# One transformer layer on one core: value weights folded into the output weights, values spread by on-chip transfers, softmax weights divided ahead of the weighing, patches and attention interleaved

## The chip, the cores and the metric

The kernel runs on one core of one Trainium2 chip. Its engines are TensorE (matrix products and transpositions, written to PSUM), VectorE, ScalarE and GpSimd (element-wise work; GpSimd reads and writes SBUF only) and SyncE, which here only issues DMA transfers. Each engine runs its own instructions in the order in which they are written, and waits on semaphores that others raise. The metric is the device time of one execution in microseconds; the median of the runs counts.

## What is computed

Sixteen pictures of 3x96x96 become 38 rows of 256 numbers each (36 patches, a class token and a second token ahead of them), 608 rows in all. One layer follows: causal attention with 16 heads of 16 columns, then a mixture of 8 experts, in which each expert takes the 10 rows of each picture that it scores highest.

```python
h = concat([cls_tok, concat([class_token, patches @ W_lin.T + b_lin]) + position_embeddings])
x = layernorm(h).reshape(b, 38, 16, 16)
q, k, v = x @ Wq.T * 256**-0.25, x @ Wk.T * 256**-0.25, x @ Wv.T      # the same 16x16 weights for every head
h = h + (softmax(causal(q @ k.T)) @ v).reshape(b, 38, 256) @ Wu.T + bu
x = layernorm(h)
scores = softmax(x @ router_w.T)                # 8 per row
gate, sel = top_k(scores.T, 10)                 # per picture and expert
y = gelu(x[sel] @ w1 + b1) @ w2 + b2
out = h.at[sel].add(y * gate)
```

## The kernel before

Rows are tiled in six groups of three pictures (114 rows; the last group has one picture, 38 rows), and attention runs over eight pairs of pictures. Everything is float32 except two small constants. All engines' orders are written out by hand in `tower`, one block for each engine, and nothing else decides what runs when; one semaphore stands for each kind of result.

The patches of a group are six accumulating matmuls (`patches`). VectorE adds position rows and takes statistics (`norm_stats`), ScalarE gives a first inverse root (`first_rstd`), VectorE refines it and normalises (`norm_apply`, whose last step `normalise` writes `xn`). TensorE transposes the group (`transpose_rows`), ScalarE copies it to `xnT` and, for the first norm, also writes `xn3`, in which each picture's rows stand three times. For two groups at a time (a unit) TensorE projects q and k; `spread_k` on VectorE writes four copies of k, each masked to one head in four, so that one matmul of 64x64 gives four heads' scores.

For a pair p, `scores` puts a causal mask and the products of 16 heads into two banks of PSUM; VectorE takes the maxima and subtracts them (`subtract_max`), ScalarE takes exponentials (`weights`, in `pr`). TensorE transposes `pr` three heads at a time (`transpose_weights`), ScalarE copies that to `pT` (`take_pT`). `values` projects a pair's values three times over, `take_v` keeps one head in three of them and a column of ones in `vb`. `weigh_values` then gives 16 columns and the sum of the weights for each head, VectorE divides by that sum (`weight_sums`, `divide_y`), and TensorE transposes the result back (`transpose_y`, copied to `yT`). `attention_out` multiplies a group's `yT` by the output weights; VectorE adds the residual (`add_rows`, with `hb`, to which GpSimd has added the bias), and the second norm follows.

The router's products of three groups (`route`) stand side by side in one bank. VectorE and ScalarE make their softmax (`router_max` to `router_divide`), `spread_router` puts each picture's and expert's scores in a row, VectorE picks the ten best (`best_eight` to `spread_slots`, which writes `lall`), `slots_back` and `select` make selection matrices and `gather` collects the tokens of a group. Groups 0 to 2 are set 0, and the first expert's matmuls (`chunk1`, `tokT` by `w1s`) start on set 0 when its tokens are copied. Set 1 is routed under these matmuls. Ten filler matmuls (`keep_warm`) stand between the last pairs. SP issues all weights at the start, as far as the four buffers of each kind go.

In TensorE's order a step for pair p holds its scores, the weighing of pair p - 1, the transposition of its own weights, and pieces of the norms and the router. All six groups' patches stand ahead of pair 0's scores.

## Time and profile before

| | before |
|---|---|
| median of 3 runs | 171.76 us (171.17 to 172.31) |
| span of the profiled execution | 170.2 us |
| TensorE busy in the span | 158.2 us (93%) |
| VectorE, ScalarE, GpSimd busy | 77.3, 62.3, 10.6 us |
| first expert matmul starts | 76.79 us |

Times in the views are microseconds from the start of the span. A busy TensorE is not TensorE at its peak, since its matmuls overlap: a group's cost on the engine is the time from its start to the next group's start. For VectorE, too, the next instruction may start shortly before the last one's end. A row of the timeline gives start, duration from the first start to the last end, engine, line, operation, what it writes and reads, its count, and in brackets how long the engine stood idle before it and what ended that.

### The profile page before, as it was taken

How to read it: one execution, taken by the hardware profiler on the slowest of the kernel's cores; microseconds unless marked ns; L12 is line 12 of the kernel's file. 1: busy time of each engine (PE TensorE's matmuls, PEld its weight loads, DVE VectorE, ACT ScalarE, POOL GpSimd, SP SyncE). 2: the span in 40 equal slices, each digit the busy share in tenths (PEclk: the TensorE clock that was granted, in tenths of full speed). 3: DMA queues.
4: the chain of work that ended last, by engine and by line, in shares of the span. 5: the costliest groups of instructions: out<-in, count | busy, mean ns of one | idle time of the engine just before them, and what ended most of it. 6: DMA issues, size and time to landing. Idle time of an engine off the chain costs nothing.

```text
span 170.2 us, 3344 instructions
## 1 busy us (share of the span) xinstructions
PE 158.2 (93%) x1320; PEld 139.9 (82%) x1320; DVE 77.3 (45%) x278; ACT 62.3 (37%) x171; POOL 10.6 (6%) x23
## 2 busy tenths in 40 slices
PE   6799999899978989999799999999999999999970
PEld 4688877687867777789689999999998899999940
DVE  0038788966979788876740111101035320202250
ACT  1102473465553445057147233333413125150030
POOL 3143111000000000120300000000000000000000
PEclk9999999999999999999999999999999999999998
DMA  5999999500000000000000558393924000000012
GB/s 153 405 381 428 429 422 420 248 4 0 6 0 4 0 4 2 0 0 4 0 0 0 200 166 377 98 399 83 410 64 187 0 0 0 4 0 0 0 60 90
DMA packets 5551, 21.47 MB, mean 126 GB/s; under 512 B 960, under 2 KB 2208, under 8 KB 3488
## 3 DMA queue, kind: packets, MB, share of 16 engines
q1 hardware_dynamic: 4672, 20.02, 30.3%
q10 hardware_dynamic: 864, 1.25, 2.3%
q8 instruction: 10, 0.16, 0.4%
q14 instruction: 5, 0.04, 0.1%
HBM read 20.64 MB, written 0.62 MB: 125 GB/s over the span
## 4 chain that ended last, share of the span: by engine, by line
PE 79%; DVE 12%; DMA 2%; ACT 2%; issue 2%
PE bank L837 79%; DVE pr L515 2%; DMA wls<-wl_dram 2%; DVE mx L508 2%; DVE stat L443 1%; DVE ys L538 1%; DVE km L502 1%; ACT pr L327 1%; DVE h L437 1%; DVE mv L448 0%; DVE rs L532 0%; DVE ve L453 0%; ACT pT L311 0%; ACT kf L303 0%; DVE lall L657 0%
## 5 line engine op out<-in xcount | busy, mean ns | idle before, releaser
L403 ACT ACTIVATE km<-bank,b1s 128x160 f32<-128x160 f32 (+2 forms) x72 | 26.9, 379 | 42.5 <-PE bank L837 38.3
L837 PE MATMUL bank<-tokT,w1s 128*128 128x160 f32 (+2 forms) x288 | 40.4, 294 | 0.0
L837 PEld LDWEIGHTS bank<-tokT,w1s 128*128 128x128 f32 x288 | 38.3, 190 | 0.2
L837 PE MATMUL bank<-km,w2s 128*128 128x160 f32 x256 | 36.1, 300 | 0.0
L837 PEld LDWEIGHTS bank<-km,w2s 128*128 128x128 f32 x256 | 35.1, 190 | 0.5 <-issue 0.4
L805 DVE TENSOR_SCALAR xps<-bank,b2s 128x150 f32<-128x150 f32 x16 | 6.0, 373 | 56.7 <-PE bank L837 56.7
L837 PE MATMUL bank<-wls,xps 128*114 128x256 f32 (+1 forms) x72 | 18.1, 410 | 1.0 <-DMA wls<-wl_dram 1.0
L837 PEld LDWEIGHTS bank<-wls,xps 128*114 128x114 f32 (+1 forms) x72 | 12.9, 185 | 5.5 <-DMA xps<-xp_dram 1.7
L327 ACT ACTIVATE pr<-pr 128x608 f32<-128x608 f32 x8 | 5.7, 710 | 10.9 <-DVE pr L515 10.9
L272 ACT ACTIVATE lnv<-ve 114x1 f32<-114x1 f32 (+1 forms) x12 | 2.4, 202 | 18.1 <-DVE ve L453 18.0
L837 PE MATMUL bank<-bds,shared 128*114 128x128 f32 x64 | 8.9, 282 | 0.0
L508 DVE TENSOR_REDUCE mx<-bank 128x8 f32<-128x304 f32 x16 | 6.8, 465 | 3.8 <-PE bank L837 3.8
L837 PEld LDWEIGHTS bank<-vb,pT 114*64 114x64 f32 x192 | 6.3, 137 | 1.9 <-ACT pT L314 1.2
L837 PEld LDWEIGHTS bank<-bds,shared 128*114 128x114 f32 x64 | 7.4, 178 | 0.3 <-issue 0.2
L837 PE MATMUL bank<-vb,pT 114*64 114x51 f32 (+1 forms) x192 | 7.0, 222 | 0.4 <-ACT pT L314 0.4
L432 DVE TENSOR_TENSOR h<-bank,add_a 114x256 f32<-114x256 f32 (+1 forms) x6 | 2.5, 420 | 10.5 <-PE bank L837 10.5
L837 PE MATMUL bank<-const,pr 128*114 128x128 f32 x48 | 6.7, 275 | 0.4 <-ACT pr L327 0.2
L515 DVE TENSOR_TENSOR pr<-bank,mx 128x304 f32<-128x304 f32 x16 | 6.7, 462 | 0.0
L837 PE MATMUL bank<-wls,pT 120*114 120x256 f32 (+1 forms) x24 | 6.6, 385 | 0.0
L252 POOL TENSOR_TENSOR shared<-shared,sc 114x240 f32<-114x240 f32 (+1 forms) x6 | 3.1, 542 | 54.1 <-DVE shared L666 54.1
L837 PE MATMUL bank<-wus,yT 128*114 128x256 f32 (+1 forms) x24 | 6.3, 387 | 0.0
L837 PEld LDWEIGHTS bank<-const,pr 128*114 128x114 f32 x48 | 5.3, 135 | 1.1 <-ACT pr L327 1.1
(92 smaller groups left out, 182.2 us busy)
## 6 DMA issues: line engine op xcount, KB each, us to landing
w1s<-w_dram SPq DMA_DIRECT2D x8, 1024.0 KB, 8.1
w2s<-w_dram SPq DMA_DIRECT2D x8, 1024.0 KB, 8.0
xps<-xp_dram SPq DMA_DIRECT2D x4, 342.0 KB, 7.7
wls<-wl_dram SPq DMA_DIRECT2D x3, 256.0 KB, 4.7
out_dram<-hb SPq DMA_DIRECT2D x5, 114.0 KB
xps<-xp_dram ACTq DMA_DIRECT2D x1, 342.0 KB, 4.1
const<-consts_dram ACTq DMA_DIRECT2D x1, 303.5 KB, 6.4
wus<-wu_dram SPq DMA_DIRECT2D x1, 256.0 KB, 8.1
```

The costliest lines, as they stand in the source:

```text
L252: nc.gpsimd.tensor_tensor(selg[0:rows(g), g, 0:E * n].rearrange("p (e s) -> p e s", e=E), sel[0:rows(g), g, 0:E * n].rearrange("p (e s) -> ...
L272: nc.scalar.activation(lnv[0:n, g:g + 1], ve[0:n, g:g + 1], ACT.Ln).then_inc(ln_done, 1)
L327: nc.scalar.activation(pr[:, p % 2, 0:HEADS, :], pr[:, p % 2, 0:HEADS, :], ACT.Exp).then_inc(exp_done, 1)
L403: nc.scalar.activation(gT[:, e % 2, c, a:b], bank[F1_BANK[i % 4]][:, 0:b - a], ACT.Gelu, bias=b1s[:, e * NH + c:e * NH + c + 1]).then_inc( ...
L432: nc.vector.tensor_tensor(h[0:n, g, :], bank[PATCH_BANK[g]][0:n, 0:D], add_a[0:n, :], ALU.add).then_inc(h_done, 1)
L437: nc.vector.tensor_tensor(h[0:n, g, :], bank[O_BANK[g]][0:n, 0:D], hb[0:n, g, :], ALU.add).then_inc(h_done, 1)
L443: nc.vector.bn_stats(stat[0:n, g, :], h[0:n, g, :]).then_inc(stats_done, 1)
L502: nc.vector.tensor_scalar(km[:, :, m, t0:t0 + n], kf[:, u % 2, :, 0:n], const[:, C_KM + m:C_KM + m + 1], None, ALU.mult).then_inc(km_done, 1)
L508: nc.vector.tensor_reduce(mx[:, p % 2, 8 * f:8 * f + 8], bank[S_BANK[f]][:, 0:8 * S].rearrange("p (h t) -> p h t", h=8), AX.X, ALU.max).th ...
L515: last = nc.vector.tensor_tensor(pr[:, p % 2, 8 * f:8 * f + 8, :], bank[S_BANK[f]][:, 0:8 * S].rearrange("p (h t) -> p h t", h=8), mx[:, p ...
L805: nc.vector.tensor_scalar(yeT[:, c, e // 4, 0:4 * full].rearrange("p (g e s) -> p g e s", g=G - 1, e=4)[:, :, e % 4, :], bank[F2_BANK[c]][ ...
L837: return nc.tensor.matmul(out_, lhsT, rhs, start=start, stop=stop, **kw)
```

## The change

Seven things change together.

1. The value projection is gone. `fold_values` multiplies the value weights into the output weights once (`wc`), and `attention_out` uses `wc`; the attention weights are applied to the normalised rows themselves. `take_v` and `xn3` go with it.
2. `vz` holds for each picture a block of 76 rows: the rows of heads 0 to 7 in the upper 38 and of heads 8 to 15 in the lower 38, zeros elsewhere, so that one matmul weighs two heads. SP fills it from `xn` by transfers within SBUF, six for a group of three pictures, two for the last: 32 in all, of 38 partitions by 512 bytes. GpSimd zeroes `vz` first. SP's later weights are issued between these transfers.
3. The weights are divided by their sums before they are weighed: VectorE sums them and takes reciprocals, GpSimd multiplies all 608 by a broadcast factor (`divide_weights`). The division of the outputs, their transposition and its copy from three places go: `weigh_values` writes `yT`'s layout itself, with 16 matmuls of 32 columns of weights. `transpose_weights` becomes 16 transpositions of 38 by 76.
4. The two maxima and the two subtractions of a pair become one instruction each, over both banks. ScalarE's two copies to `pT` become one.
5. q and k are projected for group 0 alone, group 1 alone, then groups 2 and 3, and 4 and 5. The masked copies of k are read from PSUM directly; for the first two units VectorE and ScalarE make two each, later ScalarE makes all four.
6. The router's products go to the bank of the transposed rows, and ScalarE copies them out (`take_logits`).
7. Patches of later groups stand between the steps of the first pairs. A weighing comes two steps after its pair's scores, and a transposition one step after. Two of the ten filler matmuls are left. In `kernel` the weights are laid out anew on the host.

```diff
-UNITS = G // 2
+UNITS = ((0,), (1,), (2, 3), (4, 5))
...
+            def values(g):
+                if g == 0:
+                    sp.wait_ge(vz_ready, 1)
+                sp.wait_ge(xn_done, g + 1)
+                for f in range(2):
+                    for b in range(pics(g)):
+                        sp.dma_start(vz[S * f:S * f + S, GB * g + b, f, :],
+                                     xn[S * b:S * b + S, g, 128 * f:128 * f + 128]).then_inc(in_v[g], 16)
...
+            values(0)
+            values(1)
+            weights1(0)
+            values(2)
+            weights2(0)
+            values(3)
+            weights1(1)
+            values(4)
+            values(5)
+            weights2(1)
...
+            def divide_weights(p):
+                pool.wait_ge(wrec_done, p + 1)
+                weights = pr[:, p % 2, :, :, :].rearrange("p t f i -> p (t f) i")
+                nc.gpsimd.tensor_tensor(weights, weights, wrec[:, p % 2, :].unsqueeze(2).to_broadcast([128, HEADS, S]),
+                                        ALU.mult).then_inc(norm_done, 1)
...
+                for m in range(KM_DVE if u < 2 else 0, 4):
+                    nc.scalar.activation(km[:, :, m, t0:t0 + n],
+                                         bank[K_BANK[u]][:, 0:2 * n].rearrange("p (c t) -> p c t", c=2),
+                                         ACT.Copy, scale=const[:, C_KM + m:C_KM + m + 1]).then_inc(km_act, 1)
...
+            def take_wc():
+                act.wait_ge(wc_ps, 1)
+                nc.scalar.activation(wc[:].rearrange("p k d -> p (k d)"), bank[Y_BANK][:, 0:2 * D],
+                                     ACT.Copy).then_inc(wc_done, 1)
...
+                nc.scalar.activation(
+                    pT[0:2 * S, p % 2, :, :], psum[0:2 * S, PT0:PT0 + 2, 0:DOUBLES * S], ACT.Copy).then_inc(pt_done, 1)
...
+            def take_logits(g):
+                act.wait_ge(logit_ps, g + 1)
+                nc.scalar.activation(lg[0:GT, g, :], bank[T_BANK[1][g]][0:GT, LOGIT_COL:LOGIT_COL + E],
+                                     ACT.Copy).then_inc(lg_done, 1)
...
+                nc.vector.tensor_reduce(mx[:, p % 2, :].rearrange("p (f h) -> p f h", f=2), scores_ps, AX.X,
+                                        ALU.max).then_inc(mx_done, 1)
...
+                dve.wait_ge(mx_done, p + 1)
+                nc.vector.tensor_tensor(
+                    pr[:, p % 2, :, :, :].rearrange("p (f m) c i -> p f (m c) i", f=2), scores_ps,
+                    mx[:, p % 2, :].rearrange("p (f h) -> p f h", f=2).unsqueeze(3).to_broadcast([128, 2, 8, S]),
+                    ALU.subtract).then_inc(sub_done, 1)
...
+            def weight_sums(p):
+                dve.wait_ge(exp_done, p + 1)
+                nc.vector.tensor_reduce(wsum[:, p % 2, :], pr[:, p % 2, :, :, :].rearrange("p t f i -> p (t f) i"),
+                                        AX.X, ALU.add).then_inc(wsum_done, 1)
...
+            def weight_factors(p):
+                dve.wait_ge(wsum_done, p + 1)
...
+                    dve.wait_ge(norm_done, p - 1)
+                nc.vector.reciprocal(wrec[:, p % 2, :], wsum[:, p % 2, :]).then_inc(wrec_done, 1)
...
+            def fold_values():
+
+                pe.wait_ge(in_bd, 16)
+                pe.wait_ge(in_wu, 16)
+                for k in range(2):
+                    last = mm(bank[Y_BANK][:, k * D:k * D + D], bds[:, 2, :], wus[:, k, :])
+                last.then_inc(wc_ps, 1)
...
+                pe.wait_ge(norm_done, p + 1)
+                if p >= 1:
...
+                for t in range(DOUBLES):
+                    for b in range(2):
+                        r = slice(64 * b, 64 * b + S)
+                        last = mm(bank[PT0 + b][0:2 * S, S * t:S * t + S], pr[r, p % 2, t, :, :], ident[r, r],
+                                  is_transpose=True)
+                last.then_inc(pt_ps, 1)
+
+            def weigh_values(p):
+                pe.wait_ge(pt_done, p + 1)
+                for g in {2 * p // GB, (2 * p + 1) // GB}:
+                    pe.wait_ge(in_v[g], 32 * pics(g))
...
+                for k in range(2):
...
+                        for t in range(4):
+                            j = 4 * k + t
+                            last = mm(bank[Y_BANK][32 * t:32 * t + 32, (2 * k + b) * S:(2 * k + b + 1) * S],
+                                      vz[0:2 * S, 2 * p + b, :, :].rearrange("p f (o t) -> p t (f o)", t=8)[:, j, :],
+                                      pT[0:2 * S, p % 2, b, S * j:S * j + S])
...
+            bd[i * HC:(i + 1) * HC, w, i * HC:(i + 1) * HC] = a(m) if w == 2 else a(m).T
+    bd[:, 0:2, :] = bd[:, 0:2, :].reshape(8, HC, 2, 128).transpose(1, 0, 2, 3).reshape(128, 2, 128)
+    wu = a(L0_attn_Wu).T.reshape(2, 2, 4, HC, D).transpose(2, 0, 3, 1, 4).reshape(128, 2, D)
```

What the order of the last steps was and is shows at three places. TensorE, from the scores of the last pair on. Before (`km,qT` are its scores, `vb,pT` a weighing, `const,pr` transposed weights, `const,ys` transposed outputs, `const` alone a filler, `const,zr` the spread router, `wus,yT` an output projection, `rws,xnT` a router product):

```order
L837 MATMUL bank<-km,qT 64x152 x8
L837 MATMUL bank<-rws,xnT 114x8 x2
L837 MATMUL bank<-vb,pT 64x51 x10
L837 MATMUL bank<-vb,pT 64x17 x2
L837 MATMUL bank<-wus,yT 114x256 x2
L837 MATMUL bank<-const,pr 114x128 x6
L837 MATMUL bank<-const,ys 128x128 x2
L837 MATMUL bank<-const 128x128 x2
L837 MATMUL bank<-const,zr 72x38 x3
L837 MATMUL bank<-vb,pT 64x51 x10
L837 MATMUL bank<-vb,pT 64x17 x2
L837 MATMUL bank<-const 128x128 x4
```

And now, from the same scores on (`pT,vz` is a weighing, `wc,yT` an output projection, `const,xn` transposed rows):

```order
L913 MATMUL psum<-km,qT 64x4x38 x8
L913 MATMUL psum<-pT,vz 32x38 x16
L913 MATMUL psum<-rws,xnT 114x8 x2
L913 MATMUL psum<-const,pr 76x38 x16
L913 MATMUL psum<-wc,yT 114x256 x2
L913 MATMUL psum<-const,xn 128x114 x2
L913 MATMUL psum<-pT,vz 32x38 x16
L913 MATMUL psum<-rws,xnT 114x8 x2
L913 MATMUL psum<-const,pr 76x38 x16
L913 MATMUL psum<-const 128x128 x2
L913 MATMUL psum<-const,zr 72x38 x3
```

Between pair 7's scores and the transposition of its weights there stood a router product, a weighing and a projection; now two weighings, two router products, pair 6's transposition, a projection and a group's transposed rows stand there. The spread router still comes between pair 7's transposition and its weighing.

ScalarE at the same place. Before (`pr` is pair 7's exponential, `lex` the router's, `pT` the copies of transposed weights, `lnv` and `r` a first inverse root):

```order
L327 ACTIVATE pr<-pr 128x608
L332 ACTIVATE lex<-lsh 114x24
L311 ACTIVATE pT<-bank 114x512
L314 ACTIVATE pT<-bank 114x256
L320 ACTIVATE yT<-bank 128x2x76
L272 ACTIVATE lnv<-ve 114x1
L274 ACTIVATE r<-lnv 114x1
L320 ACTIVATE yT<-bank 128x2x76
```

And now (`lg` is a copied router product):

```order
L328 ACTIVATE lnv<-ve 114x1
L330 ACTIVATE r<-lnv 114x1
L376 ACTIVATE yT<-psum 128x2x76
L382 ACTIVATE lg<-psum 114x8
L371 ACTIVATE pT<-psum 76x608
L392 ACTIVATE lex<-lsh 114x24
L376 ACTIVATE yT<-psum 128x2x76
```

The router's exponential stood ahead of pair 7's copy to `pT`, and stands behind it now.

VectorE, from the router's softmax of set 0 to the first instruction of its selection (`MAX`). Before (`ys` is pair 7's or 6's divided output, `rsum`, `rrec`, `zr` and `sc` the softmax, `h<-bank,hb` the residual addition of group 3):

```order
L563 TENSOR_TENSOR lsh<-bank,rmax 114x24
L538 TENSOR_TENSOR ys<-bank,rs 128x256
L570 TENSOR_REDUCE rsum<-lex 114x3
L437 TENSOR_TENSOR h<-bank,hb 114x256
L575 RECIPROCAL rrec<-rsum 114x3
L443 BN_STATS stat<-h 114x6
L591 SCALAR_TENSOR_TENSOR zr<-lex,rrec,const 114x24 x3
L448 BN_AGGR mv<-stat 114x2
L580 TENSOR_TENSOR sc<-lex,rrec 114x24
L604 MAX top<-bank 72x8
```

And now (`xn` is group 3's normalisation; `h<-psum,hb`, just ahead of `MAX`, is the residual addition of group 4):

```order
L622 TENSOR_TENSOR lsh<-lg,rmax 114x24
L547 TENSOR_SCALAR nt<-nt 114x1
L552 TENSOR_TENSOR rstd<-r,nt 114x1
L565 TENSOR_SCALAR xn<-h,mv,rstd 114x256
L629 TENSOR_REDUCE rsum<-lex 114x3
L634 RECIPROCAL rrec<-rsum 114x3
L650 SCALAR_TENSOR_TENSOR zr<-lex,rrec,const 114x24 x3
L639 TENSOR_TENSOR sc<-lex,rrec 114x24
L519 TENSOR_TENSOR h<-psum,hb 114x256
L663 MAX top<-psum 72x8
```

The addition that stands last ahead of the selection was group 3's and is group 4's now, and group 4's projection needs pair 7.

## Rows read from the trace of the kernel before

**Rows 1.** The page's first line: span and instructions.

```profile
span 170.2 us, 3344 instructions
```

**Rows 2.** Busy time (instructions) by stretch: TensorE, its weight loads, VectorE, ScalarE, GpSimd; clock.

```profile
25.90:62.20 36.30, 33.15 (x462) 27.42 (x461) 29.47 (x87) 17.68 (x48) 0.72 (x1) 1.00 0.19 76
62.20:76.80 14.60, 14.41 (x134) 11.92 (x134) 12.15 (x57) 5.64 (x19) 1.72 (x3) 1.00 0.01 2
...
165.00:170.00 5.00, 0.00 (x0) 0.00 (x0) 0.23 (x1) 0.00 (x0) 0.00 (x0) 0.92 0.31 100
```

**Rows 3.** Timeline of TensorE: the fourth group's patches, and the first two projections.

```profile
14.94 2.75 PE L837 MATMUL bank<-wls,xps 128*114 128x256 f32 x12
...
20.32 1.70 PE L837 MATMUL bank<-xnT,bds 128*128 128x228 f32 x8
```

**Rows 4.** Timeline of TensorE in a late pair's step.

```profile
55.48 1.03 PE L837 MATMUL bank<-wus,yT 128*114 128x256 f32 x4
56.44 0.32 PE L837 MATMUL bank<-constb 38*64 38x304 bf16 x4
...
57.21 0.88 PE L837 MATMUL bank<-vb,pT 114*64 114x51 f32 x24
58.02 0.56 PE L837 MATMUL bank<-rws,xnT 128*114 128x8 f32 x4
58.44 1.11 PE L837 MATMUL bank<-bds,shared 128*114 128x128 f32 x8
60.03 0.44 PE L837 MATMUL bank<-const,ys 128*128 128x128 f32 x2 [0.49 <-DVE ys L538]
60.31 0.82 PE L837 MATMUL bank<-const,pr 128*114 128x128 f32 x6
```

**Rows 5.** Timeline of VectorE in the same step.

```profile
56.54 0.42 DVE L437 TENSOR_TENSOR h<-bank,hb 114x256 f32<-114x256 f32 x1 [0.78 <-PE bank L837]
...
57.75 0.84 DVE L508 TENSOR_REDUCE mx<-bank 128x8 f32<-128x304 f32 x2
58.51 0.84 DVE L515 TENSOR_TENSOR pr<-bank,mx 128x304 f32<-128x304 f32 x2
59.28 0.24 DVE L532 RECIPROCAL rs<-bank 128x16 f32<-128x16 f32 x1
...
59.90 0.21 DVE L459 SCALAR_TENSOR_TENSOR nt<-r,ve 114x1 f32<-114x1 f32 x1
...
60.85 0.68 DVE L525 TENSOR_TENSOR vb<-bank,const 114x512 f32<-114x512 f32 x1
```

**Rows 6.** Groups of GpSimd by shape: busy us, mean ns of one, idle before.

```profile
L246 POOL TENSOR_TENSOR hb<-h,bus 114x256 f32<-114x256 f32 x5 | 3.6, 727 | 8.8 <-DVE h L432 7.3 <-DMA bus<-bu_dram 1.5
L252 POOL TENSOR_TENSOR shared<-shared,sc 114x240 f32<-114x240 f32 x5 | 2.9, 587 | 54.1 <-DVE shared L666 54.1
...
L252 POOL TENSOR_TENSOR shared<-shared,sc 38x80 f32<-38x80 f32 x1 | 0.3, 315 | 0.0
```

**Rows 7.** Groups of ScalarE by shape.

```profile
L327 ACT ACTIVATE pr<-pr 128x608 f32<-128x608 f32 x8 | 5.7, 710 | 10.9 <-DVE pr L515 10.9
L311 ACT ACTIVATE pT<-bank 114x512 f32<-114x512 f32 x8 | 4.8, 596 | 1.5 <-PE bank L837 1.5
...
L320 ACT ACTIVATE yT<-bank 128x152 f32<-128x152 f32 x8 | 2.4, 299 | 2.9 <-PE bank L837 2.9
```

**Rows 8.** Timelines of VectorE and TensorE: pair 7's maximum, the selection, the experts' start.

```profile
62.26 0.85 DVE L508 TENSOR_REDUCE mx<-bank 128x8 f32<-128x304 f32 x2 [0.72 <-PE bank L837]
...
66.86 0.20 DVE L604 MAX8 top<-bank 72x8 f32<-72x38 f32 x1 [0.51 <-PE bank L837]
...
69.43 0.51 DVE L657 TENSOR_TENSOR lall<-slot,const 72x342 bf16<-72x342 f32 x1
...
76.79 1.99 PE L837 MATMUL bank<-tokT,w1s 128*128 128x90 f32 x16
```

**Rows 9.** Timeline of SP's queue: five issues of patches.

```profile
2.15 2.70 SPq L212 DMA_DIRECT2D xps<-xp_dram  x5
```

More of the change, by code:

```diff
@@ L58, in unit_rows, with unit_of, km_act_count @@
 def unit_rows(u):
-    return min(2 * GT, TOK - 2 * GT * u)
+    return sum(rows(g) for g in UNITS[u])
+def unit_of(p):
+    g = (2 * p + 1) // GB
+    return next(u for u, gs in enumerate(UNITS) if g in gs)
+def km_act_count(u):
+    return sum(4 - (KM_DVE if v < 2 else 0) for v in range(u + 1))
 def pair_needs(g):
@@ L223, in _ @@
                 sp.dma_start(w2s[:, e % NBUF, :, :], w2[e, :, :, :]).then_inc(in_w2[e % NBUF], 16)
+            values(0)
[8 more added lines that the diff above has]
+            weights2(1)
+            for e in range(2, E):
+                weights1(e)
+                weights2(e)
             for g in range(G):
@@ L247, in _ @@
                                         ALU.add).then_inc(hb_done, 1)
+            def divide_weights(p):
[3 more added lines that the diff above has]
+                                        ALU.mult).then_inc(norm_done, 1)
+            residual(0)
+            residual(1)
+            residual(2)
+            divide_weights(0)
+            residual(3)
+            divide_weights(1)
+            residual(4)
+            divide_weights(2)
+            residual(5)
+            for p in range(3, PAIRS):
+                divide_weights(p)
             for g in range(G):
@@ L511, in subtract_max @@
                 if p >= 2:
                     dve.wait_ge(pt_ps, p - 1)
-                for f in range(2):
-                    dve.wait_ge(mx_done, 2 * p + f + 1)
-                    last = nc.vector.tensor_tensor(
-                        pr[:, p % 2, 8 * f:8 * f + 8, :],
-                        bank[S_BANK[f]][:, 0:8 * S].rearrange("p (h t) -> p h t", h=8),
-                        mx[:, p % 2, 8 * f:8 * f + 8].unsqueeze(2).to_broadcast([128, 8, S]), ALU.subtract)
-                last.then_inc(sub_done, 1)
@@ L725, in _ @@
-            subtract_max(7)
+            weight_sums(3)
+            weight_factors(3)
+            subtract_max(4)
+            weight_sums(4)
+            add_rows(0, 1)
+            weight_factors(4)
+            row_stats(0, 1)
+            mean_var(0, 1)
+            var_eps(0, 1)
+            subtract_max(5)
+            norm_apply(0, 1)
+            weight_sums(5)
+            add_rows(1, 1)
+            weight_factors(5)
+            row_stats(1, 1)
+            mean_var(1, 1)
+            var_eps(1, 1)
@@ L963, in weigh_values @@
-                last.then_inc(pv_ps, 1)
-            def transpose_y(p):
-                pe.wait_ge(y_done, p + 1)
-                for c in range(2):
-                    last = mm(bank[Y_BANK][:, c * 128:c * 128 + 128], ys[:, p % 2, 8 * c:8 * c + 8, :], ident,
-                              is_transpose=True)
-                last.then_inc(yt_ps, 1)
+                        for t in range(4):
[3 more added lines that the diff above has]
+                                      pT[0:2 * S, p % 2, b, S * j:S * j + S])
@@ L1093, in _ @@
             patches(1)
-            patches(2)
+            patches(2, range(0, 2))
             transpose_rows(0, 0)
-            patches(3)
-            transpose_rows(1, 0)
-            patches(4)
+            patches(2, range(2, 4))
             project_q(0)
             project_k(0)
-            transpose_rows(2, 0)
-            transpose_rows(3, 0)
-            values(0)
-            patches(5)
+            patches(2, range(4, 6))
+            transpose_rows(1, 0)
             scores(0)
-            values(1)
+            patches(3, range(0, 2))
@@ L1108, in _ @@
             project_q(1)
             project_k(1)
+            patches(3, range(2, 6))
+            transpose_rows(2, 0)
+            scores(1)
+            patches(4, range(0, 3))
             transpose_weights(0)
-            scores(1)
+            fold_values()
+            patches(4, range(3, 6))
+            transpose_rows(3, 0)
+            project_q(2)
+            project_k(2)
+            scores(2)
+            patches(5, range(0, 3))
             weigh_values(0)
-            values(2)
+            transpose_weights(1)
@@ L1142, in _ @@
-            scores(7)
+            transpose_weights(2)
+            project_q(3)
+            project_k(3)
+            scores(4)
+            weigh_values(2)
+            attention_out(0)
+            transpose_weights(3)
+            scores(5)
+            weigh_values(3)
+            attention_out(1)
+            transpose_weights(4)
+            transpose_rows(0, 1)
+            scores(6)
+            weigh_values(4)
+            route(0)
+            transpose_weights(5)
+            transpose_rows(1, 1)
@@ L1233, in shape_constants @@
         c[:, C_KM + m] = 0.25 * ((p % 64) // HC == m)
-    for i in range(HEADS):
-        c[:, C_M3 + i] = p // S == i % 3
     for b in range(GB):
```

535 lines of the change are left out of this document (246 added, 289 removed).

## Prediction

> **What bounds the kernel now.** The span is 170.2 us [rows 1]; the three runs have a median of 171.76, so some 1.6 us lie around a span, and the sum below is made against 170.2. I read the page first, then the stretches, then TensorE's and VectorE's order of time for one pair. The stretches [rows 2] show TensorE busy for 33.15 of 36.3 us in the pairs and 14.41 of 14.6 us in the end of attention, where VectorE is close behind (12.15). After 76.79, where the first expert matmul starts [rows 8], the experts take the last 93.4 us; the change leaves that work and its order as they are. So what counts is when that first expert matmul starts.
>
> One late pair takes 5.8 us now; rows 4 and 5 show one. TensorE [rows 4], start to start: scores 0.77, weighing 0.81, router 0.42, values about 1.1 and then a wait of 0.49 for VectorE, transposed outputs 0.28, transposed weights 0.7, transposed rows 0.25, output projection 0.96: 5.8 together. VectorE [rows 5]: first half of a normalisation 1.21 (h to mx), maximum 0.76, subtraction 0.77, division 0.62, second half 0.95, masked values 0.68. Both are near full, and each waits once for the other.
>
> **What comes off TensorE.** Values: 1.1 x 8, of which 0.97 is start to start, so 7.8 us. Transposed outputs: 0.28 x 8 = 2.2. Eight of ten filler matmuls, at the 0.28 of two such, or more: 1.1 at least. Added once: the folded weights, two matmuls of 256 columns, like one projection, 0.9.
>
> **New shapes on TensorE**, which no row shows. Weighing becomes 16 matmuls of 32 columns of weights in place of 12 of 64. The row has 24 entries (two for each matmul) in 0.81, 0.034 each with two halves of the array side by side [rows 4]; 32 entries at that are 1.1 us (upper end), and with four quarters side by side and half the weight columns 0.45 (lower end). I take 0.55, since the row is bound by its weight columns. Transposing becomes 16 of 38x76 in place of 6 of 128x114, which take 0.113 each; at that 1.8 us (upper end), with 76 of 114 columns and two halves side by side 0.6 (lower end). I take 0.7, nearest to the row of two halves side by side. So a pair of TensorE work falls from 2.8 to 1.3 us, and the engine alone could save over 11 us. It is not alone.
>
> **VectorE.** Masked values (0.68) and output division (0.62) go; 12 key masks become 4. A sum over 608 weights comes: two halves of a maximum are 0.76 [rows 5], so 0.75, and a reciprocal 0.2. A late pair is then 1.5 (maximum, subtraction) + 0.95 + 0.75 + 1.21 + 0.2 = 4.6 us against 5.8. **ScalarE** gains key masks and loses copies; one copy of 608 for pT lies between 0.60 (512) and 0.71 (608) [rows 7]: 0.68. **GpSimd** gets the division of 608. Its multiplication with a broadcast operand took 587 ns for 240 and 315 for 80, 1.7 ns an element: 1.21 us; its addition of 256 took 727 [rows 6], which gives with the same 0.18 of fixed cost 2.1 ns and 1.48. I take 1.4; the bounds are 1.2 and 1.75, the upper one if the 2.1 is met by 0.3 of waiting.
>
> **The schedule, laid out by these durations**, every engine in its own order: a reader of TensorE's result starts 0.15 to 0.2 us after the next group could (a group's duration against the next start in rows 4), any other 0.05 after what it waits for.
> Start: three groups of patches end at 14.7 in both (the fourth group begins at 14.94, after one pair of transpositions, [rows 3]). In the new order two pairs of transpositions (0.2 each), the first two projections (of 228 columns they take 1.70 [rows 3]; of 114, 0.9) and a wait of 1.1 for VectorE's second normalisation come among them: pair 0's scores start at 17.2 and are read at 18.1, eight us before now.
> Pair 0 to 1, 4.8: VectorE's 1.5 + 0.95, the key masks on VectorE and ScalarE (0.7 each, one behind the other since they read one bank), then scores 0.92: read at 22.9.
> Pair 1 to 2, 8.1, TensorE: patches 1.3, a wait of 0.7 for the first division, transposition 0.7, folding 0.9, patches 1.3, rows 0.2 with 0.45 for their copy, two projections 1.5, scores 0.92: 31.0.
> Pair 2 to 3: 1.3 + 0.55 + 0.7 + 1.3 + 0.2 + 0.92 = 5.0: 35.8; VectorE reaches it at 36.3, after the last patches' statistics.
> Pair 3 to 4, 5.5, a chain: 1.5 + 0.95 on VectorE, transposed rows and their wait, 0.7 of transposition, two projections 1.0, scores 0.92: 41.8.
> Pairs 4 to 5 and 5 to 6, 4.4 and 4.5, VectorE's own work: its maxima start at 46.2 and 50.7.
> Pair 6 to 7, 5.3: its 1.5 + 1.0 end in the rows that TensorE transposes (0.3) before it projects (0.96); VectorE waits for that, then has 1.4 of work left. Pair 7's maximum starts at 56.0; now it starts at 62.26 [rows 8]: 6.3 us are won.
>
> **The end of attention gives them back.** From that maximum to the first expert matmul it is 14.5 us now. The new chain: maximum and subtraction 1.5, the normalisation put ahead of the sum 0.95, sum 0.75, residual addition 0.45, reciprocal 0.2: 3.85. GpSimd 1.4, transposing 0.9 to its reader, pT 0.68. Then the router's exponential, which ScalarE now has behind pT (ahead of it before): 0.15, and its sum, reciprocal and three products: 0.95. The spread router matmul 0.6, with weighing behind it 0.75; yT 0.3 [rows 7]; projection 1.07. That is 10.7, and only then VectorE's addition of group 4 runs, which is queued ahead of the eight best, so they wait though the spread router was ready 2.1 us earlier. Now they start at 66.86 and the slots end at 69.43 + 0.51 = 69.94: 3.1 [rows 8]. With two additions (0.34 each) and two sets of statistics among them instead of a division, 4.0. From the slots on it is 6.85 now; the new order has fewer fillers and rows there, but both token copies queue on ScalarE behind the last logits: 6.1. Sum 10.7 + 4.0 + 6.1 = 20.8: the first expert matmul at 56.0 + 20.8 = 76.8, against 76.79. What is queued behind the late addition is VectorE's whole routing and with it every gather; TensorE stands idle for 2.9 us there.
>
> The 32 transfers of values cost no time by this: SP issues one in 0.54 us (five in 2.70 [rows 9]), so the first six are out by 16 and are read at 32, those of the last groups by 40 and are read at 59. They hold back expert weights on SP, the last of the first eight until 42; the first use is at 76.8.
>
> **The rivals.**
> *Faster: TensorE stays the bound.* If VectorE's and GpSimd's links are shorter than rows of other shapes say, or run under TensorE's work, the removed 11 us count in part. For it: TensorE is busiest in rows 2. Against it: VectorE's 4.6 a pair come from its own rows. Whole, the expert matmul starts near 65 and the run takes 160; half of the way 166; the small pieces at their lower ends alone (0.2 of GpSimd four times, 0.1 of each shape) give only 1.3 us: 170.5. It decides for faster once the last chain is under 19 us. Chance 0.27.
> *Slower: the small pieces at their upper ends.* GpSimd 1.75, transposing 1.4 to 1.8, weighing 1.1 lie on the path twice before pair 3, once in pair 4 and once in the end: 1.0 + 1.3 + 0.7 + 1.6 = 4.6: 176.4. It decides from about 0.4 us too much at each of these places. For it: the shapes stand in no row. Chance 0.22.
> *Slower: the clock.* The granted clock is 1.00, the 2.4 GHz level, in the pairs and the end of attention, and 0.92 in the last 5 us, when TensorE is idle [rows 2]. The new order leaves it idle for 2.7 us ahead of the last patches' rows, 2.9 ahead of the slots, and drops fillers. If it fell there, the 4 us of matmuls between slots and experts, and the first of the experts, would take up to twice as long: 176. The Trainium skill ("TensorE: Matmul & The Clock Gate", Part 4 and "Why this matters for your kernels") says that an idle TensorE is throttled to half its clock and that transpositions do not count as busy as matmuls do; by that the stretch from pair 6 on, full of transpositions, is where it would fall. The trace agrees on the fall when idle; whether transpositions count no row here shows. Chance 0.07.
> *Slower: values land late.* All share SP's queue with the 1 MB weights, which stand ahead of later ones. The first weighing waits only if a transfer lands over 15 us after its issue; two us late at pairs 6 and 7 give 174. Chance 0.04.
> *The change does little*, since its gain is given back: that is the forecast.
>
> **How the numbers follow.** Likeliest: no change, 170.2 + 1.6 = 171.8 us, chance 0.40 for within 1% (170.0 to 173.5, about what a measurement of this kernel can tell from none). Its own range is 170 to 173.5. Faster 0.27; slower 0.22 + 0.07 + 0.04 = 0.33. The range reaches to the upper ends, 176, and half way into the faster case, 166.5.
>
> **What would show it.** Right: pair 0's scores near 17, pair 7's maximum near 56, GpSimd multiplications of 1.2 to 1.5, 16 weighing matmuls in 0.5 to 0.6 and 16 transpositions in 0.7; in the end, VectorE idle before a residual addition near 66 to 67 and eight best right after it; TensorE idle for lall near 68 to 71; first expert matmul near 77. Wrong: eight best that start with the spread router, pair 7 before 54 or after 58, a granted clock under 1.00 before 165, a weighing that waits for a transfer.

## Result and profile of the changed kernel

The changed kernel takes 185.16 us (median of 4 runs, 183.66 to 186.48) against 171.85 us for the kernel before on the same chip: 1.072 times as long, 95% interval 1.067 to 1.077. The forecast was 171.8 us and a range up to 176, so it was wrong by 13.4 us. The profiled execution took 183.66 us, with a span of 181.7 us against 170.2 [rows 1]. Executions of one kernel can differ by the clock that they are granted (full_clock, below: 170.8 to 172.5 us at a mean clock of 0.996 to 0.998, and three more at 174.2, 175.3 and 184.6 with 0.987, 0.977 and 0.910); the ratios leave such ones out.

The page of the changed kernel, first line and two of its rows of 40 slices (tenths of busy time for TensorE; tenths of full speed for the clock that it was granted):

```profile
span 181.7 us, 3472 instructions
...
PE   6797899949599869696999999999999999999980
...
PEclk9999999978955975555558999999999999999996
```

The clock row is what is new: 5 is the 1.2 GHz level. Before, it was 1.00 in the pairs and in the end of attention [rows 2]. The same by stretches, cut where the granted clock changed (columns as in rows 2):

```profile
17.60:38.80 21.20, 17.50 (x220) 12.74 (x219) 17.22 (x45) 11.00 (x27) 5.67 (x6) 1.00 0.51 171
38.90:42.20 3.30, 3.30 (x34) 2.90 (x36) 0.59 (x2) 1.61 (x4) 1.21 (x1) 0.50 0.42 108
42.30:49.10 6.80, 5.72 (x140) 4.06 (x133) 5.11 (x11) 3.51 (x11) 1.21 (x1) 1.00 1.02 422
49.20:59.30 10.10, 8.75 (x133) 6.33 (x133) 7.48 (x22) 4.36 (x12) 2.42 (x2) 0.50 0.49 205
59.40:66.10 6.70, 4.60 (x82) 3.52 (x82) 5.42 (x24) 3.47 (x11) 1.21 (x1) 1.00 0.00 0
66.20:96.80 30.60, 27.53 (x133) 22.30 (x134) 13.42 (x63) 7.46 (x24) 3.17 (x6) 0.50 0.00 1
97.00:175.00 78.00, 77.85 (x566) 75.30 (x566) 15.16 (x55) 26.57 (x71) 0.00 (x0) 1.00 0.29 109
```

TensorE ran at half speed for 44 us in three stretches, the longest from 66 to 97: the end of attention and the first experts. What it did before each fall stands in its timeline (start, duration, instruction; in brackets the idle time before it and what ended that):

```profile
38.70 0.33 PE L913 MATMUL psum<-const,xn 38*128 38x38 f32 x2 [2.65 <-DVE xn L565]
...
49.99 0.64 PE L913 MATMUL psum<-const,xn 114*128 114x114 f32 x2 [1.47 <-DVE xn L565]
...
63.83 0.50 PE L913 MATMUL psum<-const,pr 38*76 38x38 f32 x16 [0.91 <-POOL pr L290]
...
66.21 0.94 PE L913 MATMUL psum<-const,zr 114*72 114x38 f32 x6 [1.25 <-DVE zr L650]
```

It stood idle for 2.65 us, for 1.47, and for 0.91 and 1.25 us, waiting for normalised rows, for GpSimd's division and for the router's softmax. Each fall comes during such a wait or just behind it. Now the end of attention, the lines that answer to rows 8:

```profile
58.66 0.79 DVE L593 TENSOR_REDUCE mx<-psum 128x16 f32<-128x608 f32 x1 [0.16 <-PE psum L913]
...
68.33 3.88 PE L913 MATMUL psum<-wc,yT 128*114 128x256 f32 x8
...
70.39 0.42 DVE L519 TENSOR_TENSOR h<-psum,hb 114x256 f32<-114x256 f32 x1 [4.14 <-PE psum L913]
...
70.73 0.19 DVE L663 MAX8 top<-psum 72x8 f32<-72x38 f32 x1
...
73.92 0.50 DVE L716 TENSOR_TENSOR lall<-slot,const 72x342 bf16<-72x342 f32 x1
...
74.48 0.45 PE L913 MATMUL psum<-constb,lall 72*114 72x8 bf16 x3 [1.40 <-DVE lall L716]
...
83.91 3.69 PE L913 MATMUL psum<-tokT,w1s 128*128 128x90 f32 x16 [1.40 <-ACT tokT L397]
```

Pair 7's maximum comes at 58.66 (forecast 56.0, before 62.26), the first expert matmul at 83.91 (forecast 76.8, before 76.79 [rows 8]). The first 16 expert matmuls take 3.69 us in place of 1.99 [rows 8].

### The profile page after: what moved, and what is told of

It is laid out like the page before. It is cut to its first block, busy times and chain, and to the rows that moved or that the text cites. A ratio compares the mean times of both kernels' runs of the same rounds, so it can differ in the third digit from the quotient of the medians.

```text
span 181.7 us, 3472 instructions
## 1 busy us (share of the span) xinstructions
PE 161.1 (89%) x1380; PEld 138.3 (76%) x1380; DVE 73.2 (40%) x246; ACT 62.6 (34%) x168; POOL 23.2 (13%) x30
## 4 chain that ended last, share of the span: by engine, by line
PE 74%; DVE 13%; DMA 4%; issue 2%; ACT 2%; SPq 1%; POOL 1%; DVEq 0%; ACTq 0%
PE psum L913 74%; DMA xps<-xp_dram 4%; DVE pr L598 3%; DVE mx L593 3%; DVE xn L565 2%; DVE km L587 1%; DVE nt L541 1%; DVE h L519 1%; SPq L223 1%; POOL pr L290 1%; DVE rstd L552 1%; DVE stat L525 1%; DVE nt L547 1%; ACT tokT L397 1%; ACT km L358 0%
## 5 line engine op out<-in xcount | busy, mean ns | idle before, releaser
L913 PE MATMUL psum<-tokT,w1s 128*128 128x160 f32 (+2 forms) x288 | 43.8, 311 | 1.4 <-ACT tokT L397 1.4
L913 PEld LDWEIGHTS psum<-tokT,w1s 128*128 128x128 f32 x288 | 41.6, 206 | 1.7 <-issue 1.5
L485 ACT ACTIVATE km<-psum,b1s 128x160 f32<-128x160 f32 (+2 forms) x72 | 27.0, 378 | 45.7 <-PE psum L913 41.8
L913 PE MATMUL psum<-km,w2s 128*128 128x160 f32 x256 | 36.1, 300 | 0.0
L913 PEld LDWEIGHTS psum<-km,w2s 128*128 128x128 f32 x256 | 35.1, 190 | 0.5 <-issue 0.4
L913 PE MATMUL psum<-wls,xps 128*114 128x256 f32 (+1 forms) x72 | 17.7, 386 | 1.6 <-DMA xps<-xp_dram 1.6
L913 PEld LDWEIGHTS psum<-wls,xps 128*114 128x114 f32 (+1 forms) x72 | 11.2, 167 | 6.2 <-DMA xps<-xp_dram 2.7
L290 POOL TENSOR_TENSOR pr<-pr,wrec 128x608 f32<-128x608 f32 x8 | 9.7, 1208 | 34.8 <-DVE wrec L612 34.8
L913 PE MATMUL psum<-shared,xn 114*128 114x240 f32 (+1 forms) x24 | 9.6, 568 | 0.0
L913 PE MATMUL psum<-wc,yT 128*114 128x256 f32 (+1 forms) x24 | 9.2, 523 | 0.0
```

The source lines that it names most:

```text
L290: nc.gpsimd.tensor_tensor(weights, weights, wrec[:, p % 2, :].unsqueeze(2).to_broadcast([128, HEADS, S]), ALU.mult).then_inc(norm_done, 1)
L485: nc.scalar.activation(gT[:, e % 2, c, a:b], bank[F1_BANK[i % 4]][:, 0:b - a], ACT.Gelu, bias=b1s[:, e * NH + c:e * NH + c + 1]).then_inc( ...
L913: return nc.tensor.matmul(out_, lhsT, rhs, start=start, stop=stop, **kw)
```

## Experiments

Theory A: TensorE's new waits cost it the clock, and that is the whole loss. Rivals: the new chain is late by itself (B); a few fillers can't hold the clock, because the small matmuls lose it (C in fill_all, fill_mid and fill_tail); the dropped fillers, not the waits, are the cause (E). An expectation that gives a letter to another rival says what it stands for. All times below are of the profiled executions, the ratios against the kernel before on the same chip. Three intervals tell where the time goes: from pair 0's maximum to pair 7's, from there to the first expert matmul, from there to the end of the span (forecast: 37.9, 20.8, 93.4). Each of them is read from one execution. Pair 0's maximum in the kernel before, the changed one, full_clock and before_idle:

```profile
27.23 0.84 DVE L508 TENSOR_REDUCE mx<-bank 128x8 f32<-128x304 f32 x2
...
17.57 0.79 DVE L593 TENSOR_REDUCE mx<-psum 128x16 f32<-128x608 f32 x1 [0.21 <-PE psum L913]
...
19.09 0.79 DVE L593 TENSOR_REDUCE mx<-psum 128x16 f32<-128x608 f32 x1 [0.27 <-PE psum L913]
...
27.01 0.84 DVE L509 TENSOR_REDUCE mx<-bank 128x8 f32<-128x304 f32 x2
```

| kernel | time | ratio [95%] | maximum 0 to 7 | to experts | to end |
|---|---|---|---|---|---|
| changed | 183.66 | 1.072 [1.067, 1.077] | 41.1 | 25.3 | 97.8 |
| fill_all | 176.57 | 1.020 [1.011, 1.030] | 41.5 | 20.6 | 93.3 |
| fill_mid | 187.19 | 1.083 [1.075, 1.091] | 40.6 | 24.6 | 101.3 |
| fill_tail | 175.45 | 1.019 [1.011, 1.026] | 41.2 | 20.5 | 93.3 |
| full_clock | 172.45 | 0.998 [0.995, 1.002] | 38.0 | 20.3 | 93.1 |
| eight_back | 187.09 | 1.092 [1.085, 1.099] | 41.2 | 28.3 | 98.1 |
| order_only | 176.36 | 1.023 [1.017, 1.030] | 41.3 | 20.8 | 93.5 |
| order_full | 171.15 | 0.995 [0.992, 0.997] | 38.0 | 19.3 | 93.2 |
| order_hold | 172.23 | 0.996 [0.993, 1.000] | 38.0 | 18.4 | 95.0 |

**Fillers in the waits.** Fillers are matmuls of the identity whose result nobody reads, put ahead of the wait into a PSUM bank that is free there. fill_all has them in the pairs and in the end of attention; fill_mid only in the pairs, fill_tail only in the end:

```
-            transpose_rows(5, 0)
+            transpose_rows(5, 0, 10)
...
+            keep_warm(4, PT0 + 1)
             transpose_weights(7)
-            keep_warm(2, S0)
+            keep_warm(7, S0)
             spread_router(0)
```

In the pairs 10 of 128 columns stand ahead of the wait in transpose_rows(5, 0), 6 and 2 in (0, 1) and (1, 1); in the end 4, 5, 6, 1 and 6 ahead of transpose_weights(7), the spread router, the slots, the first gather and the first expert matmul: 40 in all (its expectation says 35, a miscount).

> The changed kernel with 35 more 128-column filler matmuls (0.28 us each by the profile of before) where TensorE stood idle: 10 ahead of transpose_rows(5,0) (2.65 us idle), 6 and 2 ahead of transpose_rows(0,1) and (1,1) (1.47, 0.56), 4 ahead of transpose_weights(7) (0.91), 5 more ahead of spread_router(0) (1.24), 6 ahead of slots_back(0) (1.40), 1 ahead of gather(0), 6 ahead of the first expert matmul (1.40). Theory A (the halved clock is the loss): the granted clock stays at 1.00 to the end, the first expert matmul comes near 78 instead of 83.9, and the experts take 93.4 from there as before: span 171 to 173, time 172 to 175. Theory B (the new chain of VectorE, GpSimd and ScalarE is late by itself, and the clock only shows it): the clock stays at 1.00 but the first expert matmul stays at 82 to 84, time 177 to 180, since only the 4.4 us between it and the return of the clock are won. Theory C (a few fillers don't hold the clock, because the small matmuls of the attention are the cause): falls at the same places, time 184 to 187.

> Only the 22 fillers of the tail (4, 5, 6, 1, 6, from transpose_weights(7) to the first expert matmul). Theory A: the falls near 39 and 49 stay and cost 1 to 2.5 us at pair 7; there is no fall at 66, so the tail runs at full clock: time 173.5 to 177. Theory B: clock 1.00 from 60 on, first expert matmul still at 82 to 84, 177 to 180. Theory C: 184 to 187.

> Only the 18 fillers of the middle (10, 6, 2, ahead of transpose_rows(5,0), (0,1), (1,1)). Theory A: no fall at 38.9 and 49.1 (13.7 us at half clock in the changed kernel), pair 7's maxima 1 to 2.5 us earlier than 58.66; the fall at 66 comes as before with some 31 us at half clock: time 182 to 184.5. Theory C: falls as in the changed kernel, 185 to 187. If the fall at 66 comes only because of the earlier ones, it goes as well, and the time is 172 to 175.

Measured: the 22 fillers of fill_tail alone win back 8.2 us of the profiled time. The clock is 1.00 from 60.2 to the last matmul, and the two intervals behind pair 7's maximum fall from 25.3 and 97.8 to 20.5 and 93.3. The clock row of its page:

```profile
PEclk9999999995696599999999999999999999999999
```

That is theory A for the end, and against C: the small matmuls are all still there. fill_mid is no faster than the changed kernel (1.083 and 1.072): its pairs have only 3.4 us at half clock, but without fillers in the end the clock falls at 66.8 and again at 77.0. So the long falls in the pairs aren't what brings on the last one. fill_all was expected at 172 to 175 and took 176.57: its clock fell from 48 to 54.8, behind a stop of 1.5 us that no wait explains (last section).

**The whole kernel at full clock.** Fewer, wider fillers; first seven, then two more where the seven uncovered a wait:

```
+            def fill(columns, free):
+                if columns:
+                    mm(bank[free][:, 0:columns], ident, const[:, 0:columns])
...
-            transpose_rows(5, 0)
+            transpose_rows(5, 0, (512, 512))
...
+            fill(384, PT0 + 1)
             transpose_weights(7)
```

512 columns each also ahead of transpose_rows(0, 1), the spread router, the slots and the experts; in full_clock 512 and 256 ahead of transpose_rows(1, 1) too.

> The changed kernel with seven wide fillers (six matmuls of 512 columns, some 0.9 us each at four times the 0.22 that a 128-column filler took start to start, and one of 384) in place of 33 narrow ones: two ahead of transpose_rows(5,0), one each ahead of transpose_rows(0,1), transpose_weights(7) (384), spread_router(0), slots_back(0) and the first expert matmul. Theory A (the clock is the loss, and a schedule at full clock is as forecast): granted clock 1.00 all through; from pair 0's maximum to pair 7's 38 to 39 us, from there to the first expert matmul 20.5, experts 93.3: span 170 to 171.5, time 171.8 to 173.3. Theory B (the pairs' chain is 3 us longer than forecast even at full clock): 40.5 to 41.5 us between the two maxima, time 174 to 175.5. The stop of 1.5 us in weighing that two runs with narrow fillers showed while expert weights loaded: if it belongs to the longer program it goes, since only 7 matmuls are added.

> The changed kernel with the seven wide fillers and two more (512 and 256 columns, 1.3 us) ahead of transpose_rows(1,1), where the run with seven showed a wait of 1.57 us and then half clock from 53.5 on. Theory A (the clock is the whole error of the forecast): granted clock 1.00 to the last matmul; pair 7's maximum 37.5 to 38.8 us after pair 0's (forecast 37.9), first expert matmul 20.2 to 21 us later (20.8), experts 93.3: time 170.5 to 172.8. Theory B (a rest of the loss is in the new chain): 173.5 to 176 at clock 1.00.

fill_wide gave no ratio: its four times lie between 174.3 and 184.9 us. Its profile shows what was missing. With the clock held so far, TensorE came early to the transposed rows of group 1 and waited 1.57 us there, and half clock followed from 53.5 to 70.6 (and once more from 77.4 to 80.8):

```profile
54.40 0.62 PE L913 MATMUL psum<-const,xn 114*128 114x114 f32 x2 [1.57 <-DVE xn L565]
```

With that wait filled too, full_clock shows what the change costs at full speed. The page's clock row, two stretches (late pairs, end of attention) and the marks:

```profile
PEclk9999999999999999999999999999999999999999
...
43.10:57.10 14.00, 12.93 (x262) 8.83 (x258) 11.81 (x33) 6.84 (x19) 2.98 (x3) 1.00 0.88 369
57.10:77.40 20.30, 16.85 (x181) 11.24 (x174) 13.76 (x60) 7.32 (x27) 3.62 (x5) 1.00 0.01 2
```
```profile
57.08 0.78 DVE L593 TENSOR_REDUCE mx<-psum 128x16 f32<-128x608 f32 x1
...
66.37 2.08 PE L913 MATMUL psum<-wc,yT 128*114 128x256 f32 x8 [0.17 <-ACT yT L376]
...
67.50 0.42 DVE L519 TENSOR_TENSOR h<-psum,hb 114x256 f32<-114x256 f32 x1 [2.84 <-PE psum L913]
...
67.84 0.19 DVE L663 MAX8 top<-psum 72x8 f32<-72x38 f32 x1
...
70.83 0.50 DVE L716 TENSOR_TENSOR lall<-slot,const 72x342 bf16<-72x342 f32 x1
...
71.39 0.32 PE L913 MATMUL psum<-constb,lall 72*114 72x8 bf16 x3 [1.48 <-DVE lall L716]
...
77.41 1.99 PE L913 MATMUL psum<-tokT,w1s 128*128 128x90 f32 x16 [0.28 <-issue]
```

The same eight projections take 2.08 us here and 3.88 in the changed kernel. First expert matmul at 77.41, forecast 76.8; ratio 0.998 [0.995, 1.002], no change that can be measured. So theory A holds for the whole loss and B falls: no rest is left for the new chain. By subtraction the halved clock cost 41.1 - 38.0 = 3.1 us in the pairs, 25.3 - 20.3 = 4.9 in the end of attention and 97.8 - 93.1 = 4.7 in the first experts; the start of pair 0 differs by 1.5 the other way (17.57 and 19.09; order_only, which has no fillers, has 18.81, so it is not theirs), and 12.7 - 1.5 is the 11.2 us between the two spans, 181.7 and 170.5.

**The dropped fillers.**

```
             weigh_values(7)
+            keep_warm(4, S0)
             transpose_rows(3, 1)
+            keep_warm(2, S0)
             attention_out(4)
...
             gather(1)
+            keep_warm(2, PT0)
```

> The changed kernel with the eight fillers put back that the change dropped, at the places nearest to the old ones: four behind weigh_values(7), two ahead of attention_out(4), two behind gather(1). Theory A (the new waits ahead of them bring the fall): granted clock 0.50 from about 66 on, as in the changed kernel, time 182 to 187. Rival E (the dropped fillers are what kept the clock): clock 1.00 from 60 on, time 174 to 177.

Slower still, 187.09 us: half clock from 65.9, as expected by A. The eight stand behind the waits of 0.91 and 1.25 us, not in them. At half clock they make attention_out(4) start at 70.99 in place of 68.33, and the wait ahead of the slots is 2.44 in place of 1.40. Rival E falls; a filler has to stand where the engine waits.

**Nothing of the change: waits in the kernel before.** before_no_fill takes out its ten fillers; before_idle puts three memsets of 768 columns (0.70 us each) on VectorE ahead of the slots; before_idle_fill adds two fillers of 512 columns ahead of slots_back(0):

```
+            for i in range(3):
+                dve.wait_ge(spared, i)
+                nc.vector.memset(spare[:], 0.0).then_inc(spared, 1)
             spread_slots(0)
```

> The kernel before without its ten fillers between the last scores and the experts. Theory A1 (waits alone decide: no wait of its TensorE in 34 to 62 is over 0.9 us and none in 62 to 77 is over 0.5): with ten fillers of 0.28 us gone the tail has 2.8 us of idle time in pieces; the clock stays at 1.00 and the time is 171 to 173. Theory A2 (those fillers are what kept the clock): the granted clock falls to 0.50 near 64 to 70 and stays there into the experts, time 178 to 186.

> The kernel before with three memsets of 768 columns on VectorE (some 0.85 us each by the 272 ns for 256, 2.5 us together) ahead of the slots of the first set: TensorE waits some 2 us in one piece there, and nothing of the change is in it. Theory A (idle TensorE loses the clock, whatever the kernel): the granted clock falls to 0.50 behind that wait, and the time is 2.5 us plus 3 to 9: 177 to 183. Theory B (the change's small matmuls are needed for it): clock 1.00, only the 2 to 2.5 us: 173.8 to 174.6.

> The kernel before with the three memsets on VectorE, and two fillers of 512 columns (0.9 us each) in the wait of 1.79 us that they made ahead of slots_back(0). Theory A (TensorE's idle time, not VectorE's delay, cost the second half of the loss): granted clock 1.00, first expert matmul near 79.3 instead of 81.9, time 173.9 to 175. Theory B (the delay costs all of it): 176.5 to 178.

before_idle: 1.027 [1.019, 1.034]. The slots' matmul before, then the wait and the stretch behind it:

```profile
70.60 0.28 PE L837 MATMUL bank<-constb,lall 72*114 72x8 bf16 x3
...
72.35 0.32 PE L841 MATMUL bank<-constb,lall 72*114 72x8 bf16 x3 [1.78 <-DVE lall L658]
...
81.87 1.99 PE L841 MATMUL bank<-tokT,w1s 128*128 128x90 f32 x16
```
```profile
62.20:72.30 10.10, 8.17 (x91) 6.51 (x90) 8.78 (x40) 2.76 (x9) 0.00 (x0) 1.00 0.01 2
72.30:81.80 9.50, 9.45 (x41) 7.71 (x41) 5.28 (x21) 2.64 (x9) 1.72 (x3) 0.64 0.00 0
```

Counted from pair 0's maximum, the slots' matmul is 2.0 us later than before and the first expert matmul 5.3; what lies between runs at half clock for 6.8 us. With the wait filled (before_idle_fill) the granted clock is 1.00 from 60 to 165, and the first expert matmul is 2.0 us later than before. The whole times agree in size but do not settle it alone: 1.019 [1.013, 1.025] with the fillers overlaps 1.027 [1.019, 1.034] without. before_no_fill, 1.009 [1.005, 1.013], gains a wait of 1.09 us for divided outputs and has 3.4 us at half clock behind it: the old fillers were worth about 1%. Theory A1 expected a clock of 1.00, and A2 expected 178 to 186 us; with 3.4 us at half clock and a median of 173.0 us it was neither.

**VectorE's order in the end.** order_only runs the selection of the first set before the residual additions, without fillers; TensorE also gathers ahead of the transposition of group 4, and ScalarE copies tokens earlier; order_full has it with the fillers of full_clock up to the spread router; order_hold also moves the first selection forward and fills ahead of transpose_rows(4,1); order_fill was order_full without the fillers ahead of transpose_rows(1,1) and with two that it no longer had room for:

```
-            add_rows(4, 1)
             best_eight(0)
-            row_stats(4, 1)
             without_best_eight(0)
...
             spread_slots(0)
+            add_rows(4, 1)
+            row_stats(4, 1)
```

> The same new order without any filler. Theory A (TensorE's idle stretches bring the fall of the clock; those of 0.91 and 1.24 us ahead of the last transposed weights and the spread router stay, the one of 1.40 ahead of the slots shrinks): the granted clock still falls near 66 and the time is 179 to 184. If the wait ahead of the slots alone decides: clock 1.00 from 60 on and 172 to 175.

> The same fillers, and the end of attention in another order: VectorE runs the whole choice of the eight best up to the slots before the residual additions of groups 4 and 5, TensorE gathers groups 0 and 1 before the transposition of group 4, ScalarE takes the tokens before the last logits. Theory C (VectorE's order costs what the forecast says, a wait of 2.1 to 2.9 us for the addition of group 4): lall ends 2.5 us sooner and the first expert matmul comes 2 to 3 us sooner than in the kernel with the same fillers, time 169 to 171. Rival D (the second set of routes is late next and gives it back ahead of slots_back(1)): the first expert matmul is 2 us sooner, the time within 1 us of the other.

> The new order at the end of attention with the fillers ahead of transpose_rows(5,0), (0,1), (1,1), the last transposed weights and the spread router, and without those ahead of the slots and of the experts, which the new order leaves no room for. Theory C (at full clock the order of VectorE is worth what its wait shows): first expert matmul 17.5 to 19.5 us after pair 7's maximum, time 168 to 170.3, faster than the kernel before by 1 to 2%. Rival D (the second set of routes gives it back): 170.5 to 172.5. If the clock falls again: 173 to 177.

> The new order with the first selection put ahead of the last statistics (its wait was 1.34 us), and a filler of 512 columns ahead of transpose_rows(4,1). If the 3.4 us at half clock behind that wait held the gain: granted clock 1.00, first expert matmul 0.7 to 1.5 us sooner than 19.3 us after pair 7's maximum, time 169 to 170.4. If the second set of routes is the bound (slots_back(1) waits 0.79 us for it and everything behind it follows): clock 1.00 but 170.8 to 172.

order_only: 176.36 us, 7 less than the changed kernel. The clock still falls at 40.5 and 50.8, but is back at 74.7, so the experts run at full clock; the expectation (179 to 184) was too high. Its end of attention began at half clock already, so this run can't tell which wait there brings on the last fall. order_fill: 0.997 [0.993, 1.002]; its profiled execution had half clock from 53.1 to 70.1, behind the unfilled 1.57 us. In order_full the choice of eight starts with the spread router and the wait of 2.84 us is gone:

```profile
56.71 0.78 DVE L593 TENSOR_REDUCE mx<-psum 128x16 f32<-128x608 f32 x1
...
64.89 0.20 DVE L663 MAX8 top<-psum 72x8 f32<-72x38 f32 x1 [0.58 <-PE psum L913]
...
70.09 3.56 PE L913 MATMUL psum<-shared,xn 114*128 114x240 f32 x8 [1.35 <-DVE shared L725]
...
75.98 2.00 PE L913 MATMUL psum<-tokT,w1s 128*128 128x90 f32 x16
...
81.54 0.37 PE L913 MATMUL psum<-constb,lall 56*114 56x8 bf16 x3 [0.79 <-DVE lall L716]
```
```profile
70.20:73.50 3.30, 3.30 (x9) 2.66 (x10) 2.61 (x9) 0.61 (x2) 1.68 (x3) 0.50 0.01 2
```

Selection 8.2 us after the maximum (10.8 in full_clock), but first expert matmul only 1.1 us sooner, with 3.4 us at half clock from 70.1 behind a wait of 1.35 us for the first selection. order_hold shortens that wait to 0.80 with the clock at 1.00 and wins 0.9 us more there, yet loses 1.8 behind it: another 3.4 us are at half clock from 81.2, behind the 0.78 us that slots_back(1) waits for the second set:

```profile
80.86 0.37 PE L913 MATMUL psum<-constb,lall 56*114 56x8 bf16 x3 [0.78 <-DVE lall L716]
```

order_full has the lowest ratio seen, 0.5% [0.3, 0.8] under the kernel before. That is not the 1 to 2% that its expectation gives under theory C; its time lies in the range of rival D there (170.5 to 172.5). Its interval overlaps that of full_clock, 0.998 [0.995, 1.002], so that the new order gains anything over the fillers alone is not shown. What an order without that last wait would give wasn't tried.

## Why the prediction was wrong

- **The failed step is the clock rival's chance and its price.** The forecast worked out two of the waits (2.7 us ahead of the last patches' rows, measured 2.65; 2.9 ahead of the slots, measured 1.40 behind work at half clock, and in full_clock 1.48 behind a filler) and saw the fillers go, but gave half clock 0.07, taking the 1.00 of rows 2 over to a kernel whose TensorE waits more. The rival was also mis-sized: it priced one fall, between the slots and the first experts, at 4 us (176 in all). There were three falls, in the pairs too, and the last held from 66 to 97: 12.7 us. The waits that it did not have are those of 1.47, 0.91 and 1.25 us.
- **Right at full clock: the schedule.** Pitches of the pairs' maxima in full_clock were 5.3, 7.6, 5.2, 5.9, 4.4, 4.4, 5.2 us, forecast 4.8, 8.1, 5.3, 5.5, 4.4, 4.5, 5.3; in sum 38.0 and 37.9. The first two are off by 0.5 each in opposite directions, so that the sum fits better than its parts is luck. The end of attention took 20.3 (20.8), with VectorE's addition of group 4 at 67.50 after 2.84 us idle (66 to 67). Its three parts were 10.4, 3.8 and 6.1 (10.7, 4.0, 6.1): up to that addition, to the end of the slots at 71.33, and to the experts. The statement that the end gives back what the pairs win is what full_clock's ratio of 0.998 shows.
- **New shapes.** GpSimd's division took 1.21 us (1.4 taken, lower bound 1.2); weighing 0.66 start to start (0.55); transposing 0.43 (0.7, lower bound 0.6: the row of wide transpositions bounded it badly). Only weighing lies above the value taken, by 0.11 and far under its upper end of 1.1, so the rival of small pieces is out:

```profile
L290 POOL TENSOR_TENSOR pr<-pr,wrec 128x608 f32<-128x608 f32 x8 | 9.7, 1208 | 34.8 <-DVE wrec L612 34.8
```
```profile
31.70 0.73 PE L913 MATMUL psum<-pT,vz 76*32 76x38 f32 x32
32.36 0.50 PE L913 MATMUL psum<-const,pr 38*76 38x38 f32 x16
32.79 1.49 PE L913 MATMUL psum<-wls,xps 128*38 128x256 f32 x6
```

- **Fillers** were booked as 1.1 us of work removed from TensorE. before_no_fill shows the other sign: without its ten the kernel before is 0.9% slower.
- **Values' transfers** were never waited for, as forecast. **TensorE as the bound** (the rival for faster) is out as well: the forecast let it decide if the last chain was under 19 us, and at full clock that chain is 20.3, with TensorE busy for 16.85 of it, fillers included.
- **The experts' 93.4 us** were unchanged as work (93.1 in full_clock), but not as time (97.8), since the clock's state is carried over their border.
- The rule cited from the Trainium skill ("TensorE: Matmul & The Clock Gate", "Why this matters for your kernels"), that an idle TensorE falls to half its clock, agrees with before_idle, where only work on VectorE was added, and TensorE's wait of 1.78 us with it; the gaps that the page warns of are longer than any wait here. Whether transpositions count for less stays open; no run told it apart.
- **Slips in the sum** moved the forecast by little: 31.0 and 5.0 are 36.0, not 35.8 (VectorE's 36.3 counts there); the terms from pair 1 to 2 add up to 8.0, not 8.1; half way to 160 is 166, not 166.5; and in rows 4 a group outlasts the next start by 0.07 to 0.16 us, not 0.15 to 0.2.

## What to carry over

A change that takes work off TensorE and leaves it waiting must be priced at both clock levels: find its new waits, and ask what the stretch behind each would cost at half speed, past the border of the stage. Test it by putting fillers into the waits themselves, ahead of the semaphore and into a free bank; if the time returns, the clock was the loss. Then mend the waits: here holding the clock brought the change back to no difference, and a new order behind it gave at most 0.5%.

## What the runs showed of the hardware

- Waits did not act alike. In full_clock TensorE waited 1.48 us ahead of the slots and kept 1.00, in order_hold 0.78 us were followed by 3.4 us at 0.50. So the length of one wait does not tell whether the clock falls. A held clock also shifts the waits: filling the first ones lengthened the one ahead of transpose_rows(1,1) from 0.56 to 1.57.
- In fill_all and fill_mid TensorE stopped in the middle of one pair's weighing, for 1.5 and 1.8 us, with nothing to wait for:

```profile
48.55 0.22 PE L913 MATMUL psum<-pT,vz 76*32 76x38 f32 x1 [1.52 <-issue]
```

In that stretch (46 to 49) the expert weights kept the transfer engines busy for 98.5% of the time in fill_mid, and one packet of an instruction queue (q8) was moved; the changed kernel had the same load there, no such packet and no stop.

```profile
q1 hardware_dynamic: 165, 1.23, 98.5%
q8 instruction: 1, 0.02, 2.0%
```

But order_hold had the same load and such a packet there, and no such stop; full_clock had both too, and a stop of only 0.45 us, in a transposition (48.97):

```profile
q1 hardware_dynamic: 166, 1.23, 98.6%
q8 instruction: 1, 0.02, 1.9%
```

So the packet and the load together don't make the stop, and that TensorE was waiting for its own next instructions behind the weights is not shown. The cause stays open. The two long stops came in the two kernels with narrow fillers in the pairs, and in no other.
